# A state-space and mixture-of-experts layer: the gate product ahead of the up product, transposes moved, the last down products in two row tiles

**Trace summary.** The page is one execution under the profiler, slowest core; times in us unless marked ns, Lnnn a source line. Parts: engine busy times, 40 slices in busy tenths (PEclk is TensorE's granted clock), DMA queues, the critical chain, the costliest instruction groups (busy, mean ns, idle before and its releaser), DMA issues.

```text
span 190.5 us, 2730 instructions
## 1 busy us (share of the span) xinstructions
PE 179.5 (94%) x807; PEld 139.8 (73%) x807; DVE 175.1 (92%) x265; ACT 118.5 (62%) x174; POOL 154.2 (81%) x120
## 2 busy tenths in 40 slices
PE   7779796999999999998999999999999999999992
PEld 2336584886877888886887788887787777778781
DVE  1699999998699998999999999999999999999992
ACT  2289995374436695857786976767777685342310
POOL 1054799999869997899999996989998999997600
PEclk9999999999999999999999999999999999999999
DMA  6844952699987999899999995999999999893006
GB/s 170 283 159 97 342 210 110 182 225 197 192 207 140 184 247 216 260 336 283 255 201 247 285 273 162 261 233 247 252 252 257 275 280 265 210 228 78 0 0 222
DMA packets 18905, 40.58 MB, mean 213 GB/s; under 512 B 2249, under 2 KB 4618, under 8 KB 18890
## 3 DMA queue, kind: packets, MB, share of 16 engines
q1 hardware_dynamic: 14202, 25.73, 42.6%
q0 software_dynamic: 4144, 14.16, 39.1%
q10 hardware_dynamic: 544, 0.52, 0.8%
HBM read 24.80 MB, written 1.18 MB: 136 GB/s over the span
## 4 chain that ended last, share of the span: by engine, by line
PE 53%; DVE 21%; issue 8%; DMA 7%; ACT 5%; POOL 3%; SPq 1%; DVEq 0%; POOLq 0%; ACTq 0%
PE ps L915 28%; PE ps L977 18%; DVE ps L748 11%; PE ps L985 4%; DMA w_r<-w 4%; DVE qs L775 4%; DVE hc L759 4%; DMA hc<-hc 3%; POOL bx L389 1%; DVE ag L789 1%; POOL hid L403 1%; PE ps L896 1%; PE ps L886 1%; ACT wg_h L501 1%; ACT L595 1%
## 5 line engine op out<-in xcount | busy, mean ns | idle before, releaser
L389 POOL TENSOR_TENSOR bx<-u,bb 128x1024 f32<-128x1024 f32 x31 | 79.4, 2561 | 1.5 <-issue 1.5
L748 DVE TENSOR_TENSOR_SCAN ps<-ps,bx 128x512 f32<-128x512 f32 x64 | 74.8, 1214 | 0.4 <-POOL bx L389 0.3
L977 PE MATMUL ps<-w_r,hid 128*128 128x256 f32 (+1 forms) x272 | 64.5, 380 | 0.3 <-POOL hid L403 0.3
L915 PE MATMUL ps<-xh,wg_h 128*128 128x512 f32 x130 | 55.5, 427 | 3.6 <-DVE qs L775 2.8
L977 PEld LDWEIGHTS ps<-w_r,hid 128*128 128x128 f32 (+1 forms) x272 | 51.0, 189 | 9.5 <-issue 1.7
L915 PE MATMUL ps<-xl,wg_h 128*128 128x512 f32 x130 | 51.3, 395 | 0.0
L915 PE MATMUL ps<-xh,wg_l 128*128 128x512 f32 x130 | 51.3, 395 | 0.0
L570 ACT ACTIVATE ps<-delta,A 128x512 f32<-128x512 f32 x64 | 41.7, 684 | 3.9 <-DVE hc L759 3.8
L585 ACT ACTIVATE th<-ps 128x512 f32<-128x512 f32 (+1 forms) x25 | 14.9, 596 | 46.1 <-PE ps L915 46.1
L759 DVE TENSOR_TENSOR hc<-ps,cc 128x512 f32<-128x512 f32 x64 | 40.5, 675 | 0.0
L403 POOL TENSOR_TENSOR hid<-ag,qs 128x512 f32<-128x512 f32 (+1 forms) x22 | 30.5, 1386 | 5.1 <-DVE ag L789 2.9
(11 more groups left out here) (90 smaller groups left out, 127.4 us busy)
## 6 DMA issues: line engine op xcount, KB each, us to landing
hc<-hc POOLq DMA_DIRECT2D x23, 512.0 KB, 7.2
bb<-rows SPq DMA_DIRECT2D x32, 256.0 KB, 5.2
cc<-rows SPq DMA_DIRECT2D x32, 256.0 KB, 4.8
w_r<-w SPq DMA_DIRECT2D x17, 384.0 KB, 7.4
hc<-soft POOLq DMA_DIRECT2D x2, 512.0 KB, 5.9
out<-xt SPq DMA_DIRECT2D x3, 256.0 KB, 2.3
xt<-x SPq DMA_DIRECT2D x1, 512.0 KB, 6.9
xl<-xnT POOLq DMA_DIRECT2D x1, 512.0 KB, 6.7
```

Of the source, the lines that this page charges most:

```text
L389: pool.tensor_tensor(bx[:, s % 2, :, :], u[:, :, tokens(b)], bs[:, None, :].to_broadcast([P, KC, L]), ALU.mult).then_inc(bx_ready, KC)
L748: dve.tensor_tensor_scan(ps[:, DA + kc, :], ps[:, DA + kc, :], bx[:, s % 2, kc, :], 0.0, ALU.mult, ALU.add).then_inc(scanned, 1)
L915: last = pe.matmul(ps[:, bank, :], gate_up(wt, m, part * KC + kc), xs[:, kc, tokens(b)], start=kc == 0 and k == 0, stop=kc == KC - 1 and k ...
L977: last = pe.matmul(acc(b)[:, j, :], units(hid, k)[:, j * P:(j + 1) * P], w_r[0:rows_used, m % WS, 2 * KC * P:], start=first and j % 2 == 0 ...
```

**Old kernel.**

- median of three runs: 191.5 us
- profiled execution, its own time: 192.26 us
- its span: 190.5 us
- PE busy: 179.5 us (94%)
- DVE busy: 175.1 us (92%)
- POOL busy: 154.2 us (81%)
- ACT busy: 118.5 us (62%)
- the chain that ended last: PE 53%, DVE 21%, issue 8%, DMA 7%, ACT 5%
- PE idle ahead of the gate and up products: 3.6 us, of it 2.8 for DVE's `qs`
- DVE idle ahead of `ag`: 4.1 us, of it 3.9 for ACT's tanh

**Reference program.**

```python
xn = layernorm(x)
# branch 1: selective scan, 16 states per feature
x_dbl = xn @ W_xproj.T                      # 64 (delta) + 16 (B) + 16 (C)
delta = softplus(x_dbl[..., :64] @ W_dt.T + b_dt)
h[t]  = exp(delta[t] * A) * h[t-1] + delta[t] * B[t] * xn[t]    # 256 x 16 states, 512 tokens
y[t]  = sum over n of h[t, :, n] * C[t, n]  + D * xn[t]
# branch 2: 8 experts of width 176, top 2 by softmax, and a shared expert of width 704
gates = top2(softmax(xn @ Wr));  s = sigmoid(xn @ Wsg)
ffn   = sum over e of gates[e] * (silu(xn @ Wg[e]) * (xn @ Wu[e])) @ Wd[e]
      + s * (silu(xn @ Sg) * (xn @ Su)) @ Sd
out   = x + y + ffn
```

**Change tried.** Three things. In steps 11 to 29 PE computes the gate before the up product in every step, where it did so only in the steps of `SILU`. The transposes of the second batch's normalised input (`turn_x(1)`) stand ahead of step 4's up product, where they stood between the down products of steps 2 and 3. In the last step, whose chunk has 64 units, DVE writes `hid` for the first two token tiles to partitions 0 to 63 and for the last two to partitions 64 to 127, in two instructions; the down weights are held in both halves of the partitions, and PE computes each token tile in its half of the rows, the two halves alternating. The semaphore that let DVE add the first half of the result while PE computed the second is gone.

```diff
+def gate_first(k):
+    return SILU[0] - 1 <= k <= SILU[-1] + 1
...
             def hidden_last(k):
...
-                dve.tensor_tensor(units(hid, k), units(ag, k), units(qs, k), ALU.mult).then_inc(hid_last, 1)
+                for i in range(2):
+                    t = slice(i * L // 2, (i + 1) * L // 2)
+                    dve.tensor_tensor(hid[i * HALF:(i + 1) * HALF, k % 2, t], ag[0:HALF, k % 2, t], qs[0:HALF, k % 2, t],
+                                      ALU.mult).then_inc(hid_last, 1)
...
                 for k in range(2):
-                    if last == NF - 1 and k == 0:
-                        dve.wait_ge(down_half, 1)
-                    else:
-                        dve.wait_ge(down_done, last + 1)
+                    dve.wait_ge(down_done, last + 1)
...
+            def down_last(k, m, b):
+                pe.wait_ge(hid_last, 2)
+                for j in range(TB // 2):
+                    for i in range(2):
+                        t = TB // 2 * i + j
+                        r = slice(HALF * i, HALF * i + HALF)
+                        last = pe.matmul(acc(b)[:, t, :], hid[r, k % 2, t * P:(t + 1) * P],
+                                         w_r[r, m % WS, 2 * KC * P:], start=False, stop=True, skip_group_check=True)
                 last.then_inc(down_done, 1)
...
             for k in range(2, 5):
+                if k == 4:
+                    turn_x(1)
                 up(k)
                 gated(k)
                 down(k - 2)
-            turn_x(1)
             down(3)
             for k in range(5, NF):
-                if k in SILU:
+                if gate_first(k):
                     gated(k)
                 up(k)
-                if whole(k) and k not in SILU:
+                if whole(k) and not gate_first(k):
                     gated(k)
...
+    down_order = order.copy()
+    down_order[FULL, HALF:] = order[FULL, :HALF]
...
-        "w": np.concatenate([gu, down[order]], axis=2),
+        "w": np.concatenate([gu, down[down_order]], axis=2),
```

More of the change, by code:

```diff
@@ L219, in build @@
         down_done = sem("down_done")
-        down_half = sem("down_half")
         bx_ready = sem("bx_ready")
@@ L971, in down @@
                 else:
-                    pe.wait_ge(hid_last, 1)
+                    return down_last(k, m, b)
                 rows_used = P if whole(k) else HALF
                 for j in range(TB):
-                    if k == NF - 1 and j == 2:
-                        last.then_inc(down_half, 1)
                     last = pe.matmul(acc(b)[:, j, :], units(hid, k)[:, j * P:(j + 1) * P],
@@ L979, in down @@
                                      start=first and j % 2 == 0, stop=True, skip_group_check=True)
+                last.then_inc(down_done, 1)
+            def down_last(k, m, b):
[6 more added lines that the diff above has]
+                                         w_r[r, m % WS, 2 * KC * P:], start=False, stop=True, skip_group_check=True)
                 last.then_inc(down_done, 1)
```

**Predicted.** The prediction took PE and DVE to share the limit: 191.5 - 0.87 (transposes) - 0.2 (gate) - 0.3 (tail) = 190.1 us, put at 190.4 because DVE and POOL might catch part of the early gain; range 189.4 to 191.5.

**Effect.** Change in run time: -0.37%.

The changed kernel takes 190.82 us (median of six runs, 190.68 to 191.27) against 191.51 us before (six runs, 191.25 to 191.85). The ratio is 0.9963 with a 95% interval of 0.9949 to 0.9976: 0.5 to 1.0 us less, 0.7 us at the centre.

What follows compares the result with a forecast made beforehand.

Steps and rivals of the forecast that it cites:

- the transposes in PE's gap: Before step 4's up product: transposes moved into PE's 1.78 us idle time cost nothing, so PE-bound work comes 0.87 us sooner.
- an allowance of 0.3 us: From 52 us on: DVE and POOL, nearly full, may catch part of the early gain, so 190.4 instead of 190.1 us.
- The gate ahead of the up product: Odd steps: tanh 1.4 us earlier ends DVE's waits of 0.18, 0.27, 0.30 us; PE waits for hid; net gain 0.2 us.
- The tail: Last down products: two row tiles take about 1.0 instead of 1.94 us, losing the addition's overlap; gain 0.3 us.
- The strongest way to slower: Waiting for hid delays PE 0.5 us in several steps between 88 and 125 us, row tiles run serially: 192.3 us.

**Why the prediction was right, and where it was not.**

The forecast was 190.4 us within 189.4 to 191.5; 190.82 us was measured, 0.5 to 1.0 us less than before. The main cause of the 0.7 us is the one it named, the transposes in PE's gap. One of its three terms had the wrong sign, though, and that the number came as near as 0.4 us is in part luck: an allowance of 0.3 us that it made for something else, and that was not needed, offset part of that error.

- **The main cause: the transposes moved into PE's gap.** Said: the path hangs on PE from 33.4 us, PE sits idle 1.78 us ahead of step 4's up product, the transposes take 0.87 us on the path, so all comes 0.87 us sooner. Right. With the transposes moved alone the kernel took 190.47 us against 191.38, by the medians 0.91 us less, and its scans gained 0.86 us by 54 us and kept it to the end. PE's idle time ahead of that product fell from 1.78 to 0.87 us. DVE could follow because it had been waiting for the tanh of just those steps, 0.93 us at step 5 before and none after.
- **An allowance of 0.3 us that was not needed.** Said: DVE and POOL, nearly full after 52 us, may catch part of the early gain. Wrong. With the transposes alone the lead is 1.81 us at 54 us and 1.78 at 169 us. DVE and POOL were still nearly full (93 and 82% of the span), but all their work came sooner, and so the lead was kept.
- **The gate ahead of the up product.** Said: with the gate first in the odd steps too, three waits of DVE for the tanh vanish, PE pays with waits for `hid`, net 0.2 us. The mechanism was right, the term too large. The waits vanished, but DVE's early arrival turned into a wait for the up product, 0.97 us in step 20, because PE's work in that stretch had not become shorter. Only the wait of 0.30 us at the point where DVE takes over as the limit was spared for good. PE's new waits are real as well: in steps 15 and 17 its gate and up products took 0.2 to 0.3 us longer, and from step 15 to step 21 its lead over before fell from 1.61 to 1.39 us. In the traces the order is worth about 0.1 us: three kernels with it gained 0.05 to 0.08 us between 54 and 169 us, four without it lost 0.01 to 0.06 us. Standing alone it changed the time by nothing that can be measured (191.54 against 191.38 us, ratio 0.9996 to 1.0031).
- **The tail: the last down products in two row tiles, both additions behind them.** Said: the products shrink from 1.94 to 1.0 us, DVE starts 0.1 us after them, the last addition ends 0.3 us sooner. Wrong in sign: with the new tail alone the kernel took 191.73 us against 191.38, 0.35 us more. The overlap that was given up was worth 0.7 us, about as counted: the old products with both additions behind them took 192.10 us. The failed step is the gain of the row tiles. Their record is 1.09 us, about as said, but DVE started 0.48 us after its end and not 0.1; 0.40 us of this passed after DVE's own wait instruction had ended. Measured from the first product to DVE's first addition they save 0.48 us (1.57 against 2.05), not 0.85. On top of 0.2 us lost there, the two last stores lost more: they are issued 0.60 us apart (185.66 and 186.26 us in the changed kernel), against 0.77 us with the old tail (185.32 and 186.09), and from the last issue to the end of the span it takes 2.8 instead of 2.6 us. The kernel with the old products and no overlap has the same 0.60 us and 2.7 us. That the closer stores get in each other's way fits this, but no run changed their distance by itself.
- **The strongest way to slower.** Said: PE waits 0.5 us in several steps, and the row tiles run one after the other, 192.3 us. Neither came. PE paid 0.2 to 0.3 us in two steps, and the tiles did overlap, only that DVE did not start as much sooner as their record is shorter.

The sum as measured: 0.86 for the transposes, 0.1 for the order, less 0.35 for the tail, is 0.6 us; the change brought 0.7. With the old tail and the other two parts the kernel took 190.46 us against 191.59 for the kernel before measured beside it (ratio 0.9922 to 0.9961); with the new tail and the transposes it took 190.88 us. The new tail is better left out.

On packing, the Trainium skill says in "TensorE: Matmul & The Clock Gate", section "Part 3: Packing small matmuls — row/col tiling", that products in different row groups run side by side and start some 4 ns apart. The trace agrees that they do: with the row tiles two products at a time are recorded 7 ns apart, and the eight weight loads take 0.73 us against 1.59 us. Of the 0.85 us by which the record shrank only 0.48 us reached the next engine here.

**What to carry to other kernels.**

Independent work of an engine that sets the end belongs in a gap where that engine waits for another, and here it brought its full length, 0.87 us of work in a gap of 1.78 us with its input ready. A wait that an engine shows was worth removing only where it handed the limit over; in a stretch that another engine bounded, the wait came back under another name one or two steps later, so compare the starts of one repeated instruction along both traces. At the end of a kernel, count what the next engine starts after and not what the record of the products says, and weigh a shorter product against the overlap and the spacing of stores that it gives up.

**What the runs showed of the hardware that was not expected.**

**The start behind packed products.** In all three kernels with row tiles the addition that waits for the last products starts 0.47 to 0.48 us after they end in the chain; without row tiles it starts at most 0.12 us after the product that it waits for. The chain parts this time in the changed kernel into 0.03 us (to 184.50 us), 0.05 us for DVE's wait instruction and 0.40 us of `issue`, and it does so alike in the other two. So the signal was not late: DVE had seen it, and started 0.40 us later. With the old products the last of these pieces has 0.04 us. Why is open. A product that ends later than the profile models it would not explain it without a signal ahead of that end, and the same three kernels also write `hid` in two instructions instead of one; no run has one without the other. The page "TensorE: Matmul & The Clock Gate" of the Trainium skill gives, in its section "The cost: per-tile semaphore tail", a tail of 25 ns plus 4.7 per tile plus 26.3 per increment; for four tiles and one increment that is an estimate of 0.07 us. That is near the 0.08 us after which DVE's wait instruction is over here, and the 0.40 us come on top.

**The clock fell in one execution.** The profiled run of the gate first alone took 193.3 us, where its median is 191.54. The windows of its trace (us, busy time of PE, PEld, DVE, ACT and POOL, granted clock, DMA share, GB/s):

```profile
31.00:33.00 2.00, 0.39 (x2) 0.38 (x3) 2.00 (x4) 1.70 (x3) 2.00 (x2) 1.00 0.04 12
33.00:34.00 1.00, 1.00 (x6) 0.68 (x4) 0.87 (x3) 0.16 (x1) 1.00 (x2) 0.97 0.56 180
34.00:35.00 1.00, 1.00 (x4) 0.84 (x3) 1.00 (x2) 0.00 (x0) 1.00 (x3) 0.50 0.88 229
35.00:36.00 1.00, 1.00 (x4) 0.77 (x3) 1.00 (x2) 0.00 (x0) 1.00 (x2) 0.50 0.65 152
36.00:37.00 1.00, 1.00 (x4) 0.81 (x3) 1.00 (x3) 0.02 (x1) 1.00 (x1) 0.50 1.10 213
37.00:38.00 1.00, 1.00 (x5) 0.83 (x5) 1.00 (x3) 1.00 (x2) 1.00 (x2) 0.82 1.04 193
```

After PE had sat idle for 1.82 us, from 33.9 us on the granted clock stood at 0.50, 1.2 instead of 2.4 GHz, for three to four us, and step 4's twelve recorded products took 4.34 us instead of 3.06. The kernel before has a gap of 1.78 us at the same place and kept 1.00 in its profiled execution, and so did the kernels with the new tail alone (1.77 us) and with the old tail without its overlap (1.74 us). Such a fall cost 1.53 us here, twice what the whole change brought. Whether the shorter gap of 0.87 us makes it rarer, these few profiled runs do not show.
